# Cross-attention on one core: the ramp up to step 3 as one written-out order for each engine

**Profile.** One profiled execution on the slowest core, in us unless ns is written; L12 is line 12 of the kernel. 1 busy time (PEld: TensorE's weight loads), 2 busy tenths in 40 slices (PEclk: granted clock), 3 DMA queues, 4 the chain that ended last, 5 costly groups with the idle time before them and its releaser, 6 DMA issues.

```text
span 1183.7 us, 32530 instructions
## 1 busy us (share of the span) xinstructions
PE 1140.7 (96%) x11072; PEld 696.6 (59%) x11072; DVE 1019.2 (86%) x1799; ACT 858.0 (72%) x1624; POOL 840.1 (71%) x941
## 2 busy tenths in 40 slices
PE   7798699999999999999999999999999999999997
PEld 2665366566665666656666566566665666656653
DVE  4745698989989889898898988989889899898895
ACT  2477577778777777777777777777787777787653
POOL 1543486877778786868787786868687777869555
PEclk9798799999999999999999999999999999999999
DMA  8111113223223232232322323223232232232222
GB/s 331 70 36 36 63 64 100 99 90 106 89 97 106 80 106 90 96 106 80 106 92 94 106 80 106 97 89 106 81 105 97 90 106 86 100 107 65 72 73 80
DMA packets 59871, 112.00 MB, mean 95 GB/s; under 512 B 6412, under 2 KB 6440, under 8 KB 59832
## 3 DMA queue, kind: packets, MB, share of 16 engines
q1 hardware_dynamic: 59832, 111.48, 27.6%
HBM read 77.90 MB, written 33.55 MB: 94 GB/s over the span
## 4 chain that ended last, share of the span: by engine, by line
PE 86%; issue 2%; POOL 2%; ACT 1%; DVE 0%; POOLq 0%; ACTq 0%; DVEq 0%
PE ps_q L1135 27%; PE ps_o L1203 26%; PE ps_t L1169 11%; PE ps_v L1188 8%; PE ps_s L1154 8%; PE ps_v L1118 4%; POOL xr L418 1%; PE ps_o L1135 0%; POOL xr L394 0%; PE ps_v L1082 0%; POOL half_den L425 0%; POOL xh L385 0%; PE ps_t L1118 0%; DVE xT_lo L847 0%; ACT xT_hi L510 0%
## 5 line engine op out<-in xcount | busy, mean ns | idle before, releaser
L394 POOL TENSOR_TENSOR xr<-xr,bp_row 128x512 f32<-128x512 f32 x128 | 163.1, 1274 | 155.9 <-ACT junk L583 155.9
L885 DVE TENSOR_REDUCE mx<-ps_s 128x8 f32<-128x512 f32 x256 | 164.8, 685 | 90.8 <-PE ps_s L1154 90.4
L425 POOL TENSOR_TENSOR half_den<-pr 128x512 f32<-128x512 f32 x128 | 162.8, 1272 | 64.6 <-ACT pr L612 35.0
L558 ACT CAST pt_hi<-ps_t 128x512 f16<-128x512 f32 x256 | 137.6, 589 | 92.5 <-PE ps_t L1169 92.5
L568 ACT ACTIVATE q_hi<-ps_q,cur_bq 128x512 f16<-128x512 f32 x126 | 86.5, 687 | 133.0 <-PE ps_q L1135 110.1
L418 POOL TENSOR_TENSOR xr<-y,xr 128x512 f32<-128x512 f32 x128 | 162.4, 1269 | 6.5 <-ACT y L535 6.5
L905 DVE TENSOR_TENSOR pt_lo<-ps_t,pt_hi 128x512 f16<-128x512 f32 x256 | 163.3, 679 | 0.0
L877 DVE SCALAR_TENSOR_TENSOR pr<-pr,ps_v 128x512 f32<-128x512 f32 x256 | 162.8, 675 | 0.0
L897 DVE TENSOR_TENSOR pr<-ps_s,mx 128x512 f32<-128x512 f32 x256 | 161.9, 673 | 0.0
L612 ACT ACTIVATE pr<-pr,exp_scale 128x1024 f32<-128x1024 f32 x128 | 146.4, 1144 | 16.4 <-DVE pr L897 16.4
L1169 PE MATMUL ps_t<-ident,pr 128*128 128x128 f32 x1024 | 140.9, 281 | 4.7 <-DVE pr L877 4.7
(11 more groups left out here) (162 smaller groups left out, 2292.7 us busy)
## 6 DMA issues: line engine op xcount, KB each, us to landing
x_in<-in_x_dram SPq DMA_DIRECT2D x128, 256.0 KB, 2.7
xr<-in_x_dram SPq DMA_DIRECT2D x128, 256.0 KB, 2.9
out_dram<-xr SPq DMA_DIRECT2D x128, 256.0 KB, 2.0
raw<-in_L_xcond_Wss_kv_dram SPq DMA_DIRECT2D x4, 512.0 KB, 5.0
cx<-in_ctx_dram SPq DMA_DIRECT2D x1, 2048.0 KB, 12.1
raw<-in_L_xcond_Wss_q_dram SPq DMA_DIRECT2D x4, 512.0 KB, 12.8
raw<-in_L_xcond_Wkv_dram SPq DMA_DIRECT2D x2, 1024.0 KB, 15.9
wq<-in_L_xcond_Wq_dram SPq DMA_DIRECT2D x1, 1024.0 KB, 16.5
```

The costliest lines, as they stand in the source:

```text
L394: pool.tensor_tensor(xr[:, s, :], xr[:, s, :], bp_row[:, :], ALU.add).then_inc(xr_ready, 1)
L425: pool.tensor_tensor(half_den[:, :, :], pr[:, off % 2, :, 0:LKV // 2], pr[:, off % 2, :, LKV // 2:LKV], ALU.add).then_inc(half_done, 1)
L885: dve.tensor_reduce(mx[:, HALF * h:HALF * (h + 1)], ps_s[:, h, :].rearrange("p (h l) -> p h l", l=LKV), AX_X, ALU.max)\
```

**Old kernel.**

- median of 3 runs: 1185.32 us (1184.29 to 1186.0)
- profiled execution: 1185.47 us, span 1183.7 us
- busy share: TensorE 96%, VectorE 86%, ScalarE 72%, GpSimd 71%
- DMA: 112.00 MB, mean 95 GB/s
- granted TensorE clock, 40 slices: 9798799999999999999999999999999999999999

**Reference program.**

```python
def _ada_ln(x, c, W_ss, b_ss):
    h = (x - mean(x)) / sqrt(var(x) + EPS)
    scale, bias = split(silu(c) @ W_ss + b_ss, 2)
    return (1.0 + scale)[:, None, :] * h + bias[:, None, :]
xq  = _ada_ln(x_q,  t_vec, Wss_q,  bss_q)
xkv = _ada_ln(x_kv, t_vec, Wss_kv, bss_kv)
q = (xq @ Wq + bq).reshape(B, Lq, 16, 32)
kv = (xkv @ Wkv + bkv).reshape(B, Lkv, 2, 16, 32)
scores = einsum('bqhd,bkhd->bhqk', q, kv[:, :, 0]) / sqrt(32)
out = einsum('bhqk,bkhd->bqhd', softmax(scores), kv[:, :, 1]).reshape(B, Lq, H)
return x_q + (out @ Wp + bp)
```

**Patch.** The ramp and steps 0 to 2 are written out call by call for every engine (`RAMP = 3`); the ordinary steps begin with step 3. The context is loaded in four pieces, two of them between the pieces of `Wss_kv`; `Wss_q` is loaded by columns, and its product is made with the weights as the stationary operand, so that the result needs no turn. The four first query units are normalised by VectorE's row statistics in place of ScalarE's two passes and GpSimd. The values are written by parity of the head, and four transfers a block place them in `v_all`, in place of four ScalarE and four VectorE copies. Each value and key block has a PSUM bank from a table, and waits are by quarter or half of a weight. The limits are found in two stages, first those of keys and values. Chunks of the context are scaled in PSUM. Small bias loads go through ScalarE's queue too. TensorE turns the identity 10 times before the first small loads and 8 times behind their turns. Here is the core of the diff:

```diff
-    MAX_SC, MAX_SH, MAX_B, LIMS = 4, 8, 12, 16
+    SQ, MAX_SC, MAX_SH, MAX_B, LIMS = 0, 2, 4, 6, 8
+    FIRST, RAMP = 4, 3
...
+        def every_step(eng, step, prime):
+
+            prime()
+            for i in range(RAMP, PER):
                 step(0, i)
...
-        def place(copy, part, t):
-
-            for hb in range(2):
-                for par in range(2):
-                    src = v16[part][LKV * hb:LKV * (hb + 1), t % 2, :]\
-                        .rearrange("p (g e d) -> p g e d", e=2, d=DH)[:, :, par, :]
-                    last = copy(v_all[LKV * par:LKV * (par + 1), part, 2 * t + hb, :, :], src)
-            return last
...
+        def chunk_bank(n):
+
+            return ps_q[:, :] if n == 2 else ps_t[:, (1 if n in (1, 4, 6) else 0), :]
+
+        def value_bank(t):
+
+            return (ps_s[:, 0, :], ps_s[:, 1, :], ps_v[:, 0, :], ps_v[:, 1, :], ps_t[:, 0, :], ps_o[:, :],
+                    ps_t[:, 1, :], ps_t[:, 0, :])[t]
+
+        def key_bank(n):
+
+            return (ps_s[:, 0, :], ps_s[:, 1, :], ps_v[:, 0, :], ps_v[:, 1, :], ps_t[:, 1, :], ps_t[:, 0, :],
+                    ps_o[:, :], ps_t[:, 1, :])[n]
+
...
+                sp.dma_start(wss[0][:, k, :], ss_rows[:, k, :]).then_inc(ld_ss[k], 16)
+                if k in (1, 2):
+                    load_context(k - 1)
+            ssq_rows = Wss_q.rearrange("(k p) n -> p k n", p=P)
+            for c in range(KC):
+                cols = slice(2 * P * c, 2 * P * (c + 1))
+                sp.dma_start(wss[1][:, :, cols], ssq_rows[:, :, cols]).then_inc(ld_ssq[c], 16)
...
+            load_context(2)
+            load_context(3)
...
+            def place_values(t):
+
+                sp.wait_ge(v_lo_done, 2 * t + 2)
+                for hb in range(2):
+                    for par in range(2):
+                        sp.dma_start(v_all[LKV * par:LKV * (par + 1), :, 2 * t + hb, :, :],
+                                     v16[LKV * hb:LKV * (hb + 1), :, t % KC, par, :]
+                                     .rearrange("p s (g d) -> p s g d", d=DH)).then_inc(v_placed[t % KC], 16)
...
+            def first_rstd():
+
+                pool.wait_ge(x_mv, FIRST)
+                pool.tensor_scalar(xveps[:, :], xmv[:, :, 1], EPS, 1.0, ALU.add, ALU.mult).then_inc(x_pool, 1)
+                pool.wait_ge(x_pool, 1)
+                pool.tensor_tensor(xrstd[:, :], xveps[:, :], half_neg[:, 0:FIRST], ALU.pow).then_inc(x_pool, 1)
...
+                context_hi(0)
+                context_hi(1)
+                value_weights_hi(0)
+                context_hi(2)
+                value_weights_hi(1)
+                sum_of_squares(wv_raw, ld_wv, 0, 1, squares[0])
+                context_hi(3)
+                sum_of_squares(wk_raw, ld_wk, 0, 0, squares[0])
+                key_weights_hi(0)
+                act.wait_ge(wv_done, KC)
+                sum_of_squares(wq[:, :, :], ld_wq, 1, 0, squares[1])
+                value_hi(0)
+                context_hi(4)
+                value_hi(1)
...
-                act.activation(v16[0][:, t % 2, :], ps_s[:, t % 2, :], ACT.Copy, scale=v_scale[:, 0:1])\
-                   .then_inc(v_hi_done, 1)
-
-            def value_hi_place(t):
-
-                act.wait_ge(v_hi_done, t + 1)
-                place(act.copy, 0, t).then_inc(v_hi_placed, 1)
+                    act.wait_ge(kv_step, V_SCALED)
+                wait(act, v_placed[t % KC], 64 * (t // KC))
+                heads = value_bank(t).rearrange("p (g e d) -> p g e d", e=2, d=DH)
+                for par in range(2):
+                    act.activation(v16[:, 0, t % KC, par, :].rearrange("p (g d) -> p g d", d=DH), heads[:, :, par, :],
+                                   ACT.Copy, scale=v_scale[:, 0:1]).then_inc(v_hi_done, 1)
...
-                    dve.tensor_tensor(seg, seg, sh, ALU.add).then_inc(c_mod, 1)
...
+                    bank = chunk_bank(n).rearrange("p (b l) -> p b l", b=BH)
+                    dve.tensor_tensor(bank, bank, sc, ALU.mult).then_inc(c_mul, 1)
                     dve.wait_ge(c_mul, n + 1)
-                    dve.tensor_tensor(seg, seg, sh, ALU.add).then_inc(c_mod, 1)
...
+            def first_stats():
+
+                for f in range(FIRST):
+                    dve.wait_ge(x_loaded[f], 16)
+                    dve.bn_stats(xst[:, f, :], x_in[:, f, :]).then_inc(x_stats, 1)
+                for f in range(FIRST):
+                    dve.wait_ge(x_stats, f + 1)
+                    dve.bn_aggr(xmv[:, f, :], xst[:, f, :]).then_inc(x_mv, 1)
...
+            def first_rows(f):
+
+                dve.wait_ge(x_pool, 2)
+                dve.tensor_scalar(x_in[:, f, :], x_in[:, f, :], xmv[:, f, 0:1], xrstd[:, f:f + 1],
+                                  ALU.subtract, ALU.mult).then_inc(x_ready, 1)
...
+                context_chunk(0)
+                context_chunk(1)
+                limits(0)
+                context_chunk(2)
+                value_weights_lo(0)
+                context_chunk(3)
+                value_weights_lo(1)
+                context_stats(1)
+                value_weights_lo(2)
+                modulation(1)
+                value_weights_lo(3)
+                context_rows(1)
+                limits_top(0)
+                key_weights_lo(0)
+                limits_copy(0)
+                context_chunk(4)
...
+            def keep_busy(count):
+
+                for _ in range(count):
+                    pe.transpose(ps_o[:, 0:P], ident[:, :], ident[:, :])
+
             pe.wait_ge(id_ready, 1)
+            keep_busy(10)
             pe.wait_ge(ld_small, 16 * 5)
             pe.transpose(ps_t[:, 0, 0:7 * KC], brow, ident[0:7 * KC, 0:7 * KC]).then_inc(small_turned, 1)
             for k in range(KC):
                 last = pe.transpose(ps_t[:, 1, B * k:B * (k + 1)], c_row[:, P * k:P * (k + 1)], ident[0:B, 0:B])
             last.then_inc(small_turned, 1)
-
+            keep_busy(8)
 
             pe.wait_ge(silu_step, 3)
-            def modulate(side, landed):
+            def modulate_rows():
+
                 for k in range(KC):
-                    pe.wait_ge(landed[k], 16)
-                    for a in range(2):
-                        last = pe.matmul((ps_s, ps_v)[side][0:B, a, :], silu_t[:, k, :],
-                                         wss[side][:, k, H * a:H * (a + 1)], start=(k == 0), stop=(k == KC - 1))
+                    pe.wait_ge(ld_ss[k], 16)
+                    for h in range(2):
...
+            def modulate_queries(half):
+
+                for m in range(KC * half, KC * (half + 1)):
+                    pe.wait_ge(ld_ssq[m // 2], 16)
+                    for k in range(KC):
+                        last = pe.matmul(ps_o[:, B * m:B * (m + 1)], wss[1][:, k, P * m:P * (m + 1)],
+                                         silu_t[:, k, :], start=(k == 0), stop=(k == KC - 1))
+                if half == 1:
+                    last.then_inc(mod_mm, 1)
...
-                pe.wait_ge(cT_done, KC)
-                pe.wait_ge(wv_done, 1)
+                modulate_rows()
+                turn_context(0)
+                turn_modulation()
+                turn_context(1)
+                turn_context(2)
+                turn_context(3)
+                modulate_queries(0)
+                modulate_queries(1)
                 value_rows(0)
-                pe.wait_ge(squared, 4)
-                pe.wait_ge(lim_done, 8)
-                pe.transpose(ps_o[0:LIMS, 0:P], lim[:, :], ident[:, :]).then_inc(lim_turned, 1)
+                pe.wait_ge(mod_ready, 4)
+                limits_turn(0)
+                turn_context(4)
+                turn_context(5)
+                limits_spread(0)
+                value_rows(1)
+                pe.wait_ge(ld_wq, 16)
+                pe.wait_ge(c_mod, TURNED)
+                shift_product(0)
+                shift_product(1)
+                value_rows(2)
+                pe.wait_ge(lim_copied, 1)
+                limits_turn(1)
                 turn_context(6)
-                pe.wait_ge(lim_topped, 2)
-                pe.matmul(ps_o[:, 0:LIMS], ones[0:LIMS, :], lim_diag[0:LIMS, :], start=True, stop=True)\
-                  .then_inc(lim_spread, 1)
+                shift_product(2)
+                limits_spread(1)
+                key_rows(0)
+                value_rows(3)
                 turn_context(7)
-                pe.wait_ge(wk_done, 1)
-                key_rows(0)
-                for n in range(1, CT):
-                    if n == KC:
-                        pe.wait_ge(cT_done, 2 * KC)
-                    value_rows(n)
-                    if n == CT - 1:
-                        turn_x(0, KC)
-                    if n < CT - 1:
-                        key_rows(n)
-                    if n == 1:
-                        bias_product()
-                    if 2 <= n <= KC + 1:
-                        turn_x(0, n - 2)
-                    if n == KC + 2:
-                        pe.wait_ge(bq_ready, 1)
```

(257 more changed lines are left out.)

595 lines of the change are left out of this document (300 added, 295 removed).

**Forecast.** TensorE was taken to bound the kernel from step 3 on. Work 103 us, start waits 8, lowered clock 4 and order waits 4 put step 3 at about 119 us; 1185.3 - 28.3 = 1157 us, between 1144 and 1170.

**Effect.** The edit saved 1.6% of the run time.

The kernel takes 1165.88 us (median of four executions, 1165.25 to 1166.21) against 1184.8 us before, a ratio of 0.984 with a 95% interval of 0.9823 to 0.9857. It is faster by 18.9 us, where 28.3 us were forecast, and lies in the range of 1144 to 1170 us. The profiled execution took 1166.21 us, with a span of 1164.4 us.

What follows compares the result with a forecast made beforehand.

Steps and rivals of the forecast that it cites:

- the shift of the start of step 3: End of the ramp: step 3 begins at about 119 us instead of 147.35, 28 us earlier; the later loop is unchanged.
- TensorE's idle time before step 3: Ramp: 31.5 us idle before; expected about 8 us of unavoidable waits and 4 us for an engine keeping its written order.
- later waits: Ramp: waits such as 4.56 us for the first probabilities should be filled by value and key products moved behind the first scores.
- The lost copies: Ramp: ScalarE and VectorE lose the copies that place the values, now transfers; no separate size was given.
- the earlier start of the context: Early ramp: with half the context loaded early, the first value product begins at about 26 us instead of 39.47.
- the lowered clock: TensorE before step 3: its cost was about 13 us before the change and was expected to be 4 us after it.
- The identity turns: Ramp: the 18 turns fall into waits and cost almost nothing; no more than 1 or 2 us was counted on from them.
- The other side: Fixed order makes VectorE and ScalarE wait on one another: 31.5 us idle stays, some 5 us clock loss, 1190 us; slower 0.02.

**Why the prediction was right in direction and 9 us too low.**

**What bounds the kernel.** The prediction said that the loop from step 3 on is TensorE's and unchanged, so that only the shift of the start of step 3 counts. That held: 21.1 us of shift less 1.8 us make the 19.3 us between the spans. The 1.8 us by which the part from step 3 on was longer (1038.2 against 1036.4 us) were not forecast. They are not fixed to the change: without the identity turns that part took 1036.5 us, with the same loop. What makes the difference was not found.

**Where the gain would come from.** The prediction said that TensorE's idle time before step 3 would shrink from 31.5 us to some 12 us. It shrank to 9.3 us, and this is the measured gain: busy time before step 3 went from 115.9 to 116.9 us. The largest part, and the main cause of the outcome, is the order that puts the value and key products 4 to 7 behind the first scores. With these eight products back in front the kernel took 1175.12 us, 9 to 11 us more than the changed kernel in its two timings (1165.88 and 1163.74 us); TensorE was idle again for 9.1 us after 100 us and lost 3.7 us to the clock, where the changed kernel loses nothing. Up to 1.5 us of the 9.1 came from row statistics that this variant puts ahead of the first key block. The prediction expected the moved products to fill later waits, such as the one of 4.56 us for the first probabilities. The kind of wait was right; the waits that came back stood before the first scores (4.29 us) and between and just behind the first three (4.8 us in all), and the first turn of the probabilities had none.

**The lost copies.** The prediction counted the placing of the values by transfers as help. With the copies back on ScalarE and VectorE the kernel took 1170.25 us, 4 to 7 us more. In its profile about half of the loss was idle time of TensorE (2.8 us) and half a lower clock (3.0 us). The new waits are before 100 us; behind that, 28 of the 64 copies cost TensorE nothing. What is left of the gain, a few us, may belong to the earlier start of the context (first value product at 34.45 instead of 39.47 us); it was not taken apart.

**The step that failed: the lowered clock.** The predicted sum up to step 3 was 103 us of work, 12 us of waits and 4 us for the lowered clock. The clock cost 12.1 us, nearly as much as before (13 us). With 1.8 us more of work (the 18 turns alone took 4.2 us, the rest less than counted) and 2.7 us less of waiting than allowed, step 3 began 7.2 us later than the forecast 119 us; with the 1.8 us of the loop that is the whole miss. In the kernel before, 7.6 of the 13 us were lost after 100 us, among the waits around the first scores. The new order removed them, and the new form of the `Wss_q` product put 6.7 us more into the first 40 us, which the prediction did not foresee. It took that product as unchanged work. As work it was, but with the weights stationary and 16 columns moving it ran at half clock from start to end, 13.68 us instead of 7.04, and the first value product started at 34.45 us, not at about 26. The form is the cause: with the wide form put back, and nothing else, the half clock ended before 24 us instead of at 40, the clock cost 4.8 us before step 3, step 3 began at 119.93 us, and the kernel took 1158.12 us. That this is only 1.1 us from the forecast is partly luck: there the work was 107.2 us, not 103, and the waits 7.9 us, not 12. In all eight profiles with the thin product the clock came back only after the first value product had begun, at 34 to 40 us, though TensorE had been busy without a break; in three of them the clock even fell inside the thin product, at 24 or 25 us.

The Trainium skill, in "TensorE: Matmul & The Clock Gate", Part 1, names 1.2 and 2.4 GHz as the clock's two states, and says that matmuls with 512 columns start 426.7 ns apart at the lower and 215.7 ns at the upper level. Here four such matmuls of the value products follow each other in 1.71 us (36.30 to 38.01, 428 ns each) at a granted clock of 0.50, and in 0.92 us (42.40 to 43.32, 230 ns each) at full clock: the trace agrees on the lower level, and on the upper one the measured 230 ns decides.

**The identity turns.** The prediction expected 1 or 2 us from them at most. They bring nothing and rather cost some: without them the kernel took 1159.31 us, with the first ten 1160.78, with the last eight 1164.09, with all 1163.74 and 1165.88 us. Of the 7.1 us between the two spans (without turns and with all), 1.7 lie in the part from step 3 on, which nothing explains. In three of the six profiles with all turns the first matmuls of the `Wss_kv` product took 592 ns instead of 1061, in the other three they did not. Where they did, nothing was won, because the product waits for its last weights. With the wide `Wss_q` product leaving the turns out moved the time by only 0.8 us (1157.36 against 1158.12 us), so most of their cost seems to pass through the half clock of the thin product. How is open. Of eight profiles with the thin product the five with waits between 10 and 15 us had the early fall at 18.5 to 20 us, and the three without had it at 24 or 25 us, one of them with all turns in place; but in the profile with the wide form the clock fell at 20.2 us without such waits. The same page, in "HAM oscillation", describes waits for DMA that are longer than the bursts of matmuls between them as what lowers the clock. The waits between 10 and 15 us here are under 1 us each and shorter than the matmuls around them, so these profiles do not show that case. After a longer wait, 4.11 us for VectorE ending at 69.03 us, the granted clock of the changed kernel was at 0.50 until about 74 us.

**The other side.** A ramp as idle as before, at 1190 us, did not come. How near it was shows the first attempt to put the products back in front: one normalisation left at its place in GpSimd's list made TensorE wait for 8.8 us, and the kernel took 1183.48 us.

**What to carry to other kernels.**

When a steady loop is bound by one engine, a ramp is worth what it leaves that engine idle: look for work that nothing needs yet and put it behind the first link of the dependent chain, on every engine's list together, since one call left behind can cost nearly as much as the whole move wins (8.4 us here). In these runs a product with 128x128 weights and 16 moving columns kept TensorE busy in the profile without bringing its clock back; where the clock is low, prefer the form with the many moving columns even if it costs a copy and a turn, and time both. Making an engine ready early for work that waits for loads gains nothing; look first at what ends last.

**What the runs showed that was not expected.**

- TensorE was busy without a break for 20 us at half clock. A full row of busy time and the row of the granted clock have to be read together.
- The granted clock and the durations disagree in the first 10 us: without turns the column says 1.00 while the first six matmuls of the `Wss_kv` product take 1014 to 1061 ns; from 10.6 us on they take 592 ns. The costs of the lowered clock given above leave this out. Early in a span the duration of one known operation is the better clock.
- The part from step 3 on was about 1036.5 us long in some profiles and 1038.1 in others, with the same loop.
